# Window attention: scores one slot later, a dense q tile with 64x32 array blocks, weight products on both row halves

## The diff under test

- TensorE makes the scores of tile k-1 in slot k, between heads 0 to 9 and heads 10 to 15 of the attention output of tile k-2, instead of those of tile k at the end of slot k.
- q is kept dense (QL), one copy of 128x512 on VectorE and one on ScalarE, in place of two of 64x512 on each. Each score matmul becomes two, one a head, with K=64 and 32 columns of weights, placed in the array by `tile_position`; their count doubles.
- In `vo` of layers 1 to 5 two groups of four matmuls alternate between the two row halves, each group into a bank of its own.
- The four head products stand in a row on TensorE; the norms' feed-forward matmuls stand ahead of them. Other banks serve for them.
- GpSimd does the whole of k (rotate, scale) before it normalises the probabilities; VectorE does the products and sums of squares of k ahead of the score shift. The gelu table is loaded before the copies of the heads.

```diff
-        QZ = sb('QZ', [P, PAIRS, 4, 2 * WIN])
+        QL = sb('QL', [P, PAIRS, P])
...
-        P_TURN, HEAD, QK_TURN = TURN[0:2], (TURN[2], *TURN), (*TURN, TURN[0])
+        P_TURN, HEAD, QK_TURN = (TURN[2], TURN[0]), (TURN[1], TURN[2], TURN[0], SCORE[0]), (*TURN, TURN[0])
... GpSimd, a slot
-                    if here(k - 1):
-                        normalise(k - 1, 0)
                     if here(k):
                         rotate(k, 0)
-                    if here(k - 1):
-                        normalise(k - 1, 1)
-                    if here(k):
+                        rotate(k, 1)
                         clamp(k, 0)
-                        rotate(k, 1)
                         inverse_norms(k, 0)
                         scale(k, 0)
                         scale(k, 1)
+                    if here(k - 1):
+                        normalise(k - 1, 0)
+                        normalise(k - 1, 1)
+                    if here(k):
+                        rotate(k, 2)
                         clamp(k, 1)
-                        rotate(k, 2)
... TensorE, scores
                         for w in windows(t):
-                            o = SCORE[a][w % 2 * DH:w % 2 * DH + DH, (pr % 4) * P + w // 2 * DH:(pr % 4) * P + w // 2 * DH + DH]
-                            c0 = t * P + (w - 1) * WIN
-                            m = pe.matmul(o, QZ[:, pr, w, :], KL[l % 2][:, pr, c0:c0 + 2 * WIN], start=False, stop=pr % 4 == 3, skip_group_check=True)
+                            for e in range(2):
+                                p0 = w % 2 * DH + e * WIN
+                                o = SCORE[a][p0:p0 + WIN, (pr % 4) * P + w // 2 * DH:(pr % 4) * P + w // 2 * DH + DH]
+                                c0 = t * P + (w - 1) * WIN
+                                m = pe.matmul(o, QL[rows(e), pr, w * WIN:(w + 1) * WIN], KL[l % 2][rows(e), pr, c0:c0 + 2 * WIN], start=False, stop=pr % 4 == 3, tile_position=(e * DH, p0), skip_group_check=True)
... TensorE, vo
+                    for i in range(4):
+                        for q in both:
+                            pr = 4 * (q // 2) + i
+                            m = pe.matmul(vo_bank(l, q)[:, i * P:(i + 1) * P], WVT[rows(q % 2), pr, :], WO[rows(q % 2), pr, :], start=True, stop=True)
+                            if i == 3:
+                                m.then_inc(s_vo.sem, 1)
... TensorE, a slot after the change (the middle ones)
+                        front(k, 0)
+                        front(k, 1)
+                        attn_out(k - 2, last=9)
+                        scores(k - 1, 0)
+                        scores(k - 1, 1)
+                        attn_out(k - 2, first=10)
+                        front(k, 2)
+                        front(k, 3)
                         turn_x(k, 0)
                         turn_x(k, 1)
                         ffn_centre(k - 2)
+                        turn_qk(k, 0)
                         ffn_var(k - 2)
+                        turn_qk(k, 1)
+                        turn_probs(k - 1, 0)
+                        turn_probs(k - 1, 1)
+                    for i in turns(k - 1):
                         heads(k - 1, i)
                         ffn_up(k - 2, 0)
                         ffn_up(k - 2, 1)
+                        turn_qk(k, 2)
                         ffn_down(k - 2)
+                        vo(l, parts)
+                        turn_qk(k, 3)
... VectorE, a slot
+                        products(k, 0)
+                        products(k, 1)
+                        norms(k, 0)
+                        norms(k, 1)
                         shift(k - 1, 0)
                         shift(k - 1, 1)
                         residual(k - 2)
+                        sums(k - 1, 0)
+                        sums(k - 1, 1)
+                        products(k, 2)
+                        keep_x(k)
                         ffn_eps(k - 2)
+                        norms(k, 2)
+                        norms(k, 3)
                         products(k, 3)
```

More of the change, by code:

```diff
@@ L235, in build @@
         s_kkept = sig('s_kkept', 2)
-        s_qkept = [sig(f's_qkept{e}', 2) for e in range(2)]
+        s_qkept = [sig(f's_qkept{a}') for a in range(2)]
         s_scores = sig('s_scores', 2)
@@ L459, in _ @@
                     pool.tensor_copy(bandb[:, first, :, :], BAND[:, first:first + 1, :].to_broadcast([P, 4, P])).then_inc(s_const.sem, 1)
[L460 removed]
+                pool.wait_ge(s_const.sem, 11)
+                pool.memset(GE[2][96:P, :], 1.0).then_inc(s_zero.sem, 1)
                 pool.wait_ge(s_zero.sem, 1)
[L462 to L463 removed]
                 for g in range(STEPS):
@@ L645, in turn_qk @@
                         pe.wait_ge(d_kept1.sem, d_kept1.at(STEPS - 1))
-                    elif c < 3:
-                        pe.wait_ge(s_hkept.sem, s_hkept.at(g - 1, c + 1))
-                    if c == 3:
+                    elif c > 1:
+                        pe.wait_ge(s_hkept.sem, s_hkept.at(g - 1, c - 1))
+                    if g == 0 and c == 3:
                         pe.wait_ge(s_kkept.sem, s_kkept.at(g, 0))
@@ L659, in scores @@
                         pe.wait_ge(s_kkept.sem, s_kkept.at(g))
-                    for kept in s_qkept:
-                        pe.wait_ge(kept.sem, kept.at(g, a))
+                    pe.wait_ge(s_qkept[a].sem, s_qkept[a].at(g))
+                    pe.wait_ge(s_hkept.sem, s_hkept.at(g - 1))
                     pe.wait_ge(s_prod.sem, s_prod.at(g, 2 + a))
@@ L677, in turn_probs @@
                     pe.wait_ge(s_normed.sem, s_normed.at(g, a))
+                    if a == 1 and here(g + 1):
+                        pe.wait_ge(s_kkept.sem, s_kkept.at(g + 1, 0))
                     for i in range(4):
@@ L688, in heads @@
                             pe.wait_ge(kept.sem, kept.at(g))
-                    if i == 3 and 0 in turns(g):
-                        pe.wait_ge(s_hkept.sem, s_hkept.at(g, 0))
+                        if here(g + 1):
+                            pe.wait_ge(s_kkept.sem, s_kkept.at(g + 1))
+                    if i == 3 and here(g + 1):
+                        pe.wait_ge(s_prod.sem, s_prod.at(g + 1, 2))
                     r = rows(wl)
@@ L703, in attn_out, with vo_first, vo @@
                         m.then_inc(s_y.sem, 1)
[L705 to L715, removed]
+                def vo_first(q):
+                    pe.wait_ge(s_vo_in.sem, 32)
+                    pe.wait_ge(d_z.sem, d_z.at(0))
+                    pe.wait_ge(s_vokept.sem, s_vokept.at(0, q - 1))
                     for i in range(4):
                         pr = 4 * (q // 2) + i
-                        m = pe.matmul(vo_bank(l, q)[:, i * P:(i + 1) * P], WVT[rows(q % 2), pr, :], WO[rows(q % 2), pr, :], start=True, stop=True)
+                        m = pe.matmul(MISC[:, i * P:(i + 1) * P], WVT[rows(q % 2), pr, :], WO[rows(q % 2), pr, :], start=True, stop=True)
                     m.then_inc(s_vo.sem, 1)
+                def vo(l, both):
+                    k = (l - 1) * TILES + 1 + both[0] // 2
+                    pe.wait_ge(s_vo_in.sem, 32 * (l + 1))
+                    pe.wait_ge(s_prod.sem, s_prod.at(k, 3))
+                    pe.wait_ge(s_vokept.sem, s_vokept.at(l, both[0] - 1))
+                    pe.wait_ge(s_hkept.sem, s_hkept.at(k - 1))
+                    for i in range(4):
[4 more added lines that the diff above has]
+                                m.then_inc(s_vo.sem, 1)
                 def fold_bias(l):
@@ L727, in fold_bias @@
                         pe.wait_ge(s_prod.sem, s_prod.at(l * TILES, 2))
+                        pe.wait_ge(s_hkept.sem, s_hkept.at(l * TILES - 1))
                     pe.wait_ge(s_vokept.sem, s_vokept.at(l))
@@ L801, in _ @@
                     if 13 <= g < 17:
-                        vo(0, g - 13)
+                        vo_first(g - 13)
                     if g == 17:
@@ L816, in _ @@
                         turn_qk(0, 3)
-                        scores(0, 0)
-                        scores(0, 1)
                 for k in SLOTS:
                     if here(k):
-                        for c in range(4):
-                            front(k, c)
-                    if k == TOTAL:
[L826 to L832, removed]
-                    if k == 1:
[L834 to L840, removed]
+                        front(k, 0)
+                        front(k, 1)
+                    if here(k - 2) and k < TOTAL:
+                        attn_out(k - 2, last=9)
+                    if here(k - 1):
+                        scores(k - 1, 0)
+                        scores(k - 1, 1)
+                    if here(k - 2) and k < TOTAL:
+                        attn_out(k - 2, first=10)
+                    if k == TOTAL:
+                        attn_out(k - 2)
+                    if k == 1:
+                        keep_clock(10, MISC)
                     if here(k):
+                        front(k, 2)
+                        front(k, 3)
                         turn_x(k, 0)
```

(105 more changed lines are left out.)

## The computation

```python
x = x + attn(layernorm(x))                 # dense causal attention, 16 heads of 64, once
y = layernorm(x)
for i in range(6):                         # six local layers
    y = attn_layer(shift_tokens(y), ...) + y   # windows of 32 queries over 64 keys
    y = ffn_layer(shift_tokens(y), ...) + y    # layernorm, two up products, gelu gate, down
return x + y
# attn_layer: q, k = l2norm(q) * qs, l2norm(k) * ks; rotary; softmax(q k) v; @ Wo
```

## Where the time went without the edit

| | |
|---|---|
| three timed runs, us | 560.81, 558.37, 559.09 (median 559.09) |
| profiled execution, us | 558.66 |
| its span on the slowest core, us | 556.4 (cores 551.5 to 556.4) |
| busy share of the span | PE 92%, weight loads 66%, VectorE 70%, ScalarE 57%, GpSimd 52% |
| 184 to 544 us | 360 us, PE busy 339.36, VectorE 276.69, GpSimd 214.84; granted clock 0.99 |
| score maxima (L1120) of tiles 0 to 17, first and last start | 169.1 and 527.5 us |
| table products, VectorE L1096 and L1097, mean ns | 686 and 681 |
| head sums L1104; score maximum L1120, shift L1124, row sums L1128, mean ns | 671; 692, 691, 674 |
| GpSimd rotation L409, scaling L416, normalising L440, mean ns | 1276, 1052, 1043 |
| ScalarE squares L889, mean ns | 596 |
| whole chain of waits | PE 33%, GpSimd 27%, VectorE 20%, issue 11% |

### One profiled run, no edit

One profiled execution on the slowest core, in us unless ns is written; L12 is line 12 of the kernel. 1 busy time (PEld: TensorE's weight loads), 2 busy tenths in 40 slices (PEclk: granted clock), 3 DMA queues, 4 the chain that ended last, 5 costly groups with the idle time before them and its releaser, 6 DMA issues.

```text
span 556.4 us, 11511 instructions; the slowest of 8 cores (551.5 to 556.4 us)
## 1 busy us (share of the span) xinstructions
PE 512.2 (92%) x4015; PEld 364.8 (66%) x4015; DVE 389.2 (70%) x880; ACT 316.5 (57%) x688; POOL 291.2 (52%) x438
## 2 busy tenths in 40 slices
PE   8699999999779999999999999999999999989886
PEld 5356765766557667667676676676766766767566
DVE  3344556658577788687787887887877878768734
ACT  2444655454444666657656666565575665655653
POOL 2421433225485574864846846657448566383510
PEclk9889999999898999999999999999999999899999
DMA  8940000020000200032001120030200300000000
GB/s 225 223 150 2 2 1 2 11 67 2 0 1 1 68 11 1 1 114 77 1 2 48 67 78 2 0 110 6 77 2 1 114 3 0 2 1 1 5 1 10
DMA packets 15291, 20.72 MB, mean 37 GB/s; under 512 B 1408, under 2 KB 11908, under 8 KB 14468
## 3 DMA queue, kind: packets, MB, share of 16 engines
q1 hardware_dynamic: 15236, 20.00, 12.0%
HBM read 19.82 MB, written 0.18 MB: 36 GB/s over the span
## 4 chain that ended last, share of the span: by engine, by line
PE 33%; POOL 27%; DVE 20%; issue 11%; ACT 3%; SPq 2%; DMA 1%; DVEq 0%; POOLq 0%
POOL T L416 10%; POOL T L409 10%; DVE NML L1120 4%; PE bank L566 4%; PE bank L673 4%; DVE RSL L1128 4%; DVE T L1097 4%; PE bank L651 3%; PE bank L758 3%; PE bank L718 3%; PE bank L575 3%; ACT PR L922 3%; PE bank L590 2%; DVE SS L1104 2%; DVE T L1096 2%
## 5 line engine op out<-in xcount | busy, mean ns | idle before, releaser
L409 POOL TENSOR_TENSOR T<-T 128x512 f32<-128x512 f32 x72 | 91.9, 1276 | 22.4 <-DVE T L1097 20.9
L440 POOL TENSOR_TENSOR PL<-PL,RIL 128x512 f32<-128x512 f32 x36 | 37.5, 1043 | 115.4 <-DVE RIL L1131 115.4
L416 POOL TENSOR_TENSOR T<-T,RN 128x512 f32<-128x512 f32 x72 | 74.9, 1052 | 6.5
L701 PEld LDWEIGHTS bank<-YS,WU 128*128 128x128 f32 x576 | 69.6, 192 | 7.7 <-issue 7.7
L701 PE MATMUL bank<-YS,WU 128*128 128x128 f32 (+1 forms) x576 | 72.2, 274 | 0.0
L651 PE MATMUL bank<-ident,T 128*128 128x128 f32 x288 | 45.7, 289 | 26.0 <-POOL T L416 18.7
L468 POOL TENSOR_SCALAR PR<-PR,RI 128x512 f32<-128x512 f32 x48 | 32.6, 692 | 66.5 <-DVE RI L1212 66.3
L631 PE MATMUL bank<-WQK,ZA 128*128 128x512 f32 x144 | 66.7, 605 | 0.0
L651 PEld LDWEIGHTS bank<-ident,T 128*128 128x128 f32 x288 | 31.3, 144 | 46.9 <-POOL T L416 25.2
L692 PE MATMUL bank<-PT,XK 64*128 64x512 f32 x132 | 59.6, 641 | 0.0
L922 ACT ACTIVATE PR<-PR,NM 128x512 f32<-128x512 f32 x48 | 34.3, 715 | 43.3 <-DVE NM L1237 43.3
(11 more groups left out here) (117 smaller groups left out, 962.9 us busy)
## 6 DMA issues: line engine op xcount, KB each, us to landing
WQK<-wqk_dram SPq DMA_DIRECT2D x6, 1024.0 KB, 6.7
WVT<-wvt_dram SPq DMA_DIRECT2D x6, 512.0 KB, 5.1
WO<-wo_dram SPq DMA_DIRECT2D x6, 512.0 KB, 6.5
W1S<-w_dram SPq DMA_DIRECT2D x6, 341.0 KB, 7.5
MASK<-mask_dram SPq DMA_DIRECT2D x3, 256.0 KB, 10.7
W2S<-w_dram SPq DMA_DIRECT2D x6, 114.0 KB
WR<-attn_Wr_dram SPq DMA_DIRECT2D x1, 512.0 KB, 11.8
W<-attn_Wk_dram SPq DMA_DIRECT2D x1, 384.0 KB, 5.9
```

What stands on the lines that cost most here:

```text
L409: pool.tensor_tensor(t1, t1, t2[:, :, ::-1, :], ALU.add).then_inc(s_rot.sem, 1)
L416: pool.tensor_tensor(t1, t1, r, ALU.mult).then_inc(s_scaled.sem, 1)
L701: m = pe.matmul(MISC[:, part(t, Y)], WU[l % 2][:, h, :], YS[:, h, part(t)], start=h == 0, stop=h == HEADS - 1)
```

## Expected

TensorE (21.2 of 22.3 us busy) and the 21.7 us loop through VectorE and GpSimd were taken to bound a slot together; some 17 slots at 0.6 to 0.7 us less give 11 us, so 548 us, range 531 to 563.

## Timing with the edit

The edit saved 5.6% of the run time.

The kernel after takes 529.32 us against 559.09 us before (medians of five runs each). The ratio is 0.944, with a 95% interval from 0.941 to 0.947.

What follows compares the result with a forecast made beforehand.

Steps and rivals of the forecast that it cites:

- the loop through VectorE and GpSimd: Path from the last turn of q to the next one, 21.7 us before the change, bounding a slot together with TensorE.
- the period of 21.7 us: Likeliest new length of a local slot, from 20.9 to 22.2 us, 0.6 us less than the 22.3 us before.
- the price of the scores: Score passes on TensorE, 64 for each half: 1.15 us if side by side, 2.3 us at present cost, 1.7 taken.
- the cheap sum: VectorE's and GpSimd's mean durations in the new order with scores near 1.15 us a half: a period of 20.9 us.
- Head products: Four attention head products in a row on TensorE: about 2.1 us where they took 3.2.
- Weights' product: Weights' product on TensorE, alternating between row halves: from 2.3 to about 1.2 us in ten slots.
- TensorE's work, forecast to stay near 21.2 us: TensorE's work per slot: near 21.2 us without the weights' product, falling to about 20.1 us with it.
- Start and tail hardly move: The stretches before and after the slots: their time should hardly change.
- The strongest way to the other side: Score passes keep 36 ns or more, draining adds, each slot grows 0.5 us: about 568 us; slower by over 0.5%, 0.20.

## Review

### Why the prediction was wrong

The forecast was 548 us (531 to 563 us), faster; measured were 529.3 us against 559.1 us. The direction was right, and less work for TensorE and a changed loop were both named; the forecast gain was less than half of the measured one, and the time lies just below the range.

**The main cause.** TensorE does about 2 us less work in a slot (57.14 us in three slots in place of 63.38), because passes on the two row halves of the array run side by side, and the new order lets that count: the scores of the previous tile run while VectorE works on the current one, and the loop through VectorE and GpSimd has slack. Slots fell from 22.2 to 20.6 us, 26.2 us over sixteen of them. Neither part does it alone. Three slots, in us (TensorE's busy time in brackets):

| | old order | new order |
|---|---|---|
| passes kept apart | 66.38 (63.38), kernel before | 68.42 (62.42) |
| passes paired | 65.26 (58.56) | 61.63 (57.14), kernel after |

In the old order the pairing took 24 us of work from TensorE and 4.4 us from the time (555.4 against 559.8 us). In the new order keeping the passes apart cost 6.79 us in three slots, of which 5.28 us is TensorE's work and 1.51 us a wait that came with moving half of the weights' product. The new order without pairing gained nothing (579.7 us, and without that wait three slots would still be at 66.9 us, an estimate), and with the pairs but the scores left at the end of the slot it took 583.7 us, against 560 to 562 us for the kernel before. Which part of the new order is needed beside the place of the scores was not taken apart.

**Step that failed: the period of 21.7 us.** The prediction took the new period to be the loop through VectorE and GpSimd, 20.9 us with cheap scores and 22.2 us with dear ones, and chose 21.7 us, 0.6 us less than before. Measured are 20.5 us (61.63 / 3), 1.6 us less than the 22.1 us of the same kinds before, and 16 slots gave 26 us in place of the 11 us forecast. Two things in it were wrong. The first is the price of the scores, set at 1.7 us for each half of a tile between 1.15 and 2.3 us: 64 passes took 1.10 us, below the lowest case. With the cheap price the same sum gave 20.9 us, which accounts for most of the miss. The second is the path. GpSimd, which the sum put on it, waits 4.0 us in a slot for the first product (63.7 us in sixteen slots) and is 5% of the chain; the chain runs through TensorE (60%) and VectorE (19%), and 0.52 us more of TensorE's work made a slot 0.5 us longer. So that the cheap sum comes within 0.4 us of the measured period is in part luck: it adds up a loop that did not set the period.

**Head products, forecast to fall from 3.2 to 2.1 us when they stand in a row.** Right: three units of 1.12 us became 1.99 us.

**Weights' product, forecast to fall from 2.3 to 1.2 us.** Right for the kernel as changed: 16 passes in 1.16 us. Row halves one after the other at one place cost only 1.68 us, so the alternating order is worth 0.5 us of the 1.1 us, and the other half comes from having all sixteen passes in a row.

**TensorE's work, forecast to stay near 21.2 us where the weights' product is not made and to fall by 1.1 us where it is.** Wrong, mostly by the same score price: it fell from 20.63 to 19.20 us in a slot without it and by 2.4 us in the two slots with it.

**Start and tail hardly move.** Wrong for the start. The fill of the zeroed q tile (1.8 us on GpSimd at 22.6 us) went with the dense q. Behind it the first normalisations had come late, and TensorE's granted clock was 0.70 to 0.83 between 20 and 30 us on seven of eight cores; after the change it is 1.00 there on all cores, and tile 0's last front products start 4.0 us earlier on core 0 (0.9 to 4.8 us on the eight cores). Put back alone, the fill brought the low clock back on three of the four cores that can be compared, the start of these four came 3.4 us later on average, and the kernel took 530.7 and 531.5 us, against 529.3 us. Slot 1 begins a further 3.5 us earlier because the scores of tile 0 no longer stand in front of it, and the tail, which holds those of the last tile, is 4.8 us longer; these two hardly change the sum.

**The strongest way to the other side, score passes that keep 36 ns or more so that each slot grows by 0.5 us.** The passes took 17 ns.

The Trainium skill bears on the step that failed. Its page "TensorEngine Tiling (Array Packing)", section Key Properties, says that tiles work independently, weight loads as well as matmuls. The trace agrees: with four tiles of 64x32 in place of two of 128x64 a pass takes 17 ns in place of 36 ns.

What was not isolated is the dense q by itself, whose copies fell from two on each of two engines to one on each (VectorE is busy 20 us less in all), and the earlier gelu table.

### What to carry to other kernels

When one engine is nearly full and a loop through others is nearly as long, work taken from the engine shows only after the loop is opened, and opening the loop shows only after the work is gone: test the two together, and read from busy and idle time per slot which one is in the way. Put matmuls that use half the rows next to each other, with nothing that needs the whole array between them; two tiny full-array matmuls of 0.12 us turned 1.99 us of head products into 3.5 us. And look at what an early fill delays: here a fill of 1.8 us went with a granted clock of 0.76 to 0.83 in the stretch behind it and a start that was 2.7 to 6.0 us later on the three cores with that clock.

### What the hardware showed that was not expected

- Passes of 64x32 tiles with 64 columns came every 17 ns (64 in 1.10 us), against 36 ns for 128x64 tiles. The Trainium skill's page "TensorEngine Tiling (Array Packing)", section Instruction Overhead, gives about 60 cycles of overhead for each matmul, 25 ns at 2.4 GHz as an estimate. The measured 17 ns lie below that and decide what a pass costs in such a row; as four tiles work side by side, they do not show the overhead of a single pass. Both row halves wrote to the same bank here, on different partitions.
- Four head products with rows 0, 0, 1, 1 took 1.99 us, as with rows 0, 1, 0, 1. Sixteen shorter passes did not do so fully: 1.68 us in halves, 1.16 us alternating.
- A head product between full-array work takes 1.05 us to the next instruction (336.10 to 337.15 us in the kernel before), while two passes of 512 columns in a row cost 0.86 us (four front passes of the kernel after start at 306.14 us and their successor at 307.86 us): 0.19 us is paid around each. The Trainium skill's page "TensorEngine Tiling (Array Packing)", section Key Properties, says that a change of tiling mode drains the engine. The 0.19 us would fit that; no run isolates it.
- With the passes kept apart in the new order TensorE's mean granted clock over the span was 0.952 to 0.972; with them paired it was 0.986 to 0.993. Why the clock fell there was not tested.
